# The gram of sample pairs in 64-column tiles, and copies that write runs of consecutive elements

## The diff under test

One gram matmul now takes two samples: 53 stationary columns (both samples' slots but the first) against 52 moving ones, in a 64-column tile. The two blocks of the result that belong to one sample each are kept, the two mixed ones are not. Half as many matmuls are left. A unit is now 8 quadruples, so a group has eight units instead of four. Because the wanted blocks of a pair lie in different rows, the copy of a unit is three ScalarE instructions: one takes the second sample's columns in all 117 rows, a semaphore wait follows, and two take the first sample's columns of each tile. The copies into `ET` and `G` run through their elements in another order: the innermost loop follows neighbours in the destination, and strides in PSUM.

```diff
-TILE_COLS = 32
-ROWS = (NJ - 1) * TILE_COLS + NF
-UNIT_P = 16
+PAIR = 2
+TILE_COLS = 64
+PROWS = PAIR * SLOTS - 1
+ROWS = TILE_COLS + PROWS
+UNIT_P = 8
...
 def et_slots(u):
-            return ET[:, NQ * t:NQ * (t + 1), :, s:s + n].rearrange("d q j f -> d f j q")
+            return ET[:, NQ * t:NQ * (t + 1), :, s:s + n]
 def t_rows(g, u):
-            return bank[...][:, 0:n * P].rearrange("d (f j q) -> d f j q", f=n, j=NJ)
+            return bank[...][:, 0:n * P].rearrange("d (f j q) -> d q j f", f=n, j=NJ)
...
 gram:
-                        for j in range(NJ):
-                            r0 = TILE_COLS * j
+                        for t in (0, 1):
+                            pair = ET[:, p, PAIR * t:PAIR * (t + 1), :]
+                            r0 = TILE_COLS * t
                             last = nc.tensor.matmul(
-                                bank[b][r0:r0 + NF, k * NF:(k + 1) * NF], ET[:, p, j, 1:], ET[:, p, j, 0:NF],
+                                bank[b][r0:r0 + PROWS, k * PAIR * NF:(k + 1) * PAIR * NF].rearrange(
+                                    "m (j f) -> m j f", j=PAIR),
+                                pair.rearrange("d j s -> d (j s)")[:, 1:], pair[:, :, 0:NF],
                                 start=True, stop=True, tile_position=(0, r0))
...
 order of the units on TensorE and ScalarE:
-                gram(g, [0]); transposes; gram(g, [1]); ... gram(g, (2, 3))
+                gram(g, [0, 1]); transposes; gram(g, [2, 3]); ... gram(g, range(4, GUNITS))
...
 copy_picked:
-                nc.scalar.activation(ET[:, :, :, s:s + n].rearrange("d p j f -> d f j p"),
-                                     bank[b][:, 0:n * GROUP].rearrange("d (f j p) -> d f j p", f=n, j=NJ),
+                nc.scalar.activation(ET[:, :, :, s:s + n],
+                                     bank[b][:, 0:n * GROUP].rearrange("d (f j p) -> d p j f", f=n, j=NJ),
 copy_gram:
+                    src = bank[b][0:ROWS, 0:UNIT_P * PAIR * NF].rearrange("m (k j f) -> m j f k", k=UNIT_P, j=PAIR)
+                    out = G[0:ROWS, :, UNIT_P * u:UNIT_P * (u + 1)]
                     wait_full(act, "G", g, u)
-                    nc.scalar.activation(G[0:ROWS, :, UNIT_P * u:UNIT_P * (u + 1)].rearrange("m f k -> m k f"),
-                                         bank[b][0:ROWS, 0:UNIT_P * NF].rearrange("m (k f) -> m k f", k=UNIT_P),
-                                         ACT.Copy).then_inc(bank_empty[b], 1)
+                    nc.scalar.activation(out, src[:, 1, :, :], ACT.Copy).then_inc(block_copied, 1)
+                    act.wait_ge(block_copied, GUNITS * g + u + 1)
+                    for r0 in (0, TILE_COLS):
+                        last = nc.scalar.activation(out[r0:r0 + NF, :, :], src[r0:r0 + NF, 0, :, :], ACT.Copy)
+                    last.then_inc(bank_empty[b], 1)
```

More of the change, by code:

```diff
@@ L107, in bank_of @@
         return (T0, T1, G0, G1)[u]
-    return {"G": (G0, G1, G0, G1), "ZT": (T0, T1), "L1": (H0, H1B), "L2": (H0, G1), "L3": (G1,)}[kind][u]
+    return {"G": (G0, G1) * (GUNITS // 2), "ZT": (T0, T1), "L1": (H0, H1B), "L2": (H0, G1), "L3": (G1,)}[kind][u]
 def group_uses(g):
@@ L115, in group_uses @@
     more = g + 1 < NGROUP
-    out = uses("T", [NT, NT + 1]) + uses("G", [0]) + uses("T", [NT + 2]) + uses("G", [1])
+    out = uses("T", [NT, NT + 1]) + uses("G", [0, 1]) + uses("T", [NT + 2]) + uses("G", [2, 3])
     out += uses("T", [NT + 3, NT + 4])
     out += uses("PICK", [0], g + 1) if more else []
-    out += uses("G", [2, 3]) + uses("L1", [0, 1]) + uses("GT", range(NGT))
+    out += uses("G", range(4, GUNITS)) + uses("L1", [0, 1]) + uses("GT", range(NGT))
     out += uses("PICK", [1], g + 1) if more else []
@@ L222, in build @@
         bank_empty = [sem(f"bank_empty{b}") for b in range(8)]
+        block_copied = sem("block_copied")
         h2_first = sem("h2_first")
@@ L268, in copy_dots @@
                         src = bank[b][NP * a:NP * (a + 1), k * P:(k + 1) * P].rearrange(
-                            "p (j f) -> p j f", j=NJ)
-                        last = copy(Z[NP * a:NP * (a + 1), :, OFF[s + a]:OFF[s + a] + NF - s - a],
-                                    src[:, :, s + a:NF])
+                            "p (t x) -> p t x", t=2)[:, :, 0:PAIR * SLOTS].rearrange("p t (k f) -> p t k f", k=PAIR)
+                        last = copy(Z[NP * a:NP * (a + 1), :, OFF[s + a]:OFF[s + a] + NF - s - a].rearrange(
+                            "p (t k) f -> p t k f", t=2), src[:, :, :, s + a:NF])
                 last.then_inc(bank_empty[b], 1)
@@ L275, in et_slots @@
             t, (s, n) = u // NT, TRUNS[u % NT]
-            return ET[:, NQ * t:NQ * (t + 1), :, s:s + n].rearrange("d q j f -> d f j q")
+            return ET[:, NQ * t:NQ * (t + 1), :, s:s + n]
         def t_rows(g, u):
             n = TRUNS[u % NT][1]
-            return bank[bank_of(("T", g, u))][:, 0:n * P].rearrange("d (f j q) -> d f j q", f=n, j=NJ)
+            return bank[bank_of(("T", g, u))][:, 0:n * P].rearrange("d (f j q) -> d q j f", f=n, j=NJ)
         @block.sync
@@ L510, in _ @@
                 transpose_rows(g, (NT, NT + 1))
-                gram(g, [0])
+                gram(g, [0, 1])
                 transpose_rows(g, [NT + 2])
-                gram(g, [1])
+                gram(g, [2, 3])
                 transpose_rows(g, (NT + 3, NT + 4))
@@ L516, in _ @@
                     pick(g + 1, 0)
-                gram(g, (2, 3))
+                gram(g, range(4, GUNITS))
                 if more:
@@ L565, in copy_gram @@
                     b = bank_of(("G", g, u))
+                    src = bank[b][0:ROWS, 0:UNIT_P * PAIR * NF].rearrange("m (k j f) -> m j f k", k=UNIT_P, j=PAIR)
+                    out = G[0:ROWS, :, UNIT_P * u:UNIT_P * (u + 1)]
                     wait_full(act, "G", g, u)
-                    nc.scalar.activation(G[0:ROWS, :, UNIT_P * u:UNIT_P * (u + 1)].rearrange("m f k -> m k f"),
-                                         bank[b][0:ROWS, 0:UNIT_P * NF].rearrange("m (k f) -> m k f", k=UNIT_P),
-                                         ACT.Copy).then_inc(bank_empty[b], 1)
+                    nc.scalar.activation(out, src[:, 1, :, :], ACT.Copy).then_inc(block_copied, 1)
[3 more added lines that the diff above has]
+                    last.then_inc(bank_empty[b], 1)
             def group(g, more):
                 copy_rows(g, [NT])
-                copy_gram(g, [0])
+                copy_gram(g, [0, 1])
                 copy_rows(g, [NT + 2])
-                copy_gram(g, [1])
+                copy_gram(g, [2, 3])
                 copy_rows(g, [NT + 4])
@@ L580, in group @@
                                      ET[:, :, :, 0].rearrange("d p j -> d j p"), ACT.Copy).then_inc(x_hi_ready, 1)
-                copy_gram(g, (2, 3))
+                copy_gram(g, range(4, GUNITS))
                 if more:
```

## The computation

```python
e = jnp.stack([tbl_0[ids[:, 0]], ..., tbl_25[ids[:, 25]]], axis=1)     # 2048 x 26 x 128
sd = jnp.einsum('bfd,bd->bf', sparse_values, dense_features)
ss = jnp.einsum('bfd,bgd->bfg', sparse_values, sparse_values)
iu, ju = jnp.triu_indices(26, k=1)
z = jnp.concatenate([dense_features, sd, ss[:, iu, ju]], axis=1)
h = jnp.concatenate([z, r_dense_features], axis=1)                     # 607 columns
h = jnp.maximum(h @ W_top1 + b_top1, 0.0)                              # 512
h = jnp.maximum(h @ W_top2 + b_top2, 0.0)                              # 256
y = h @ W_top3
```

## Where the time went without the edit

| what | before |
|---|---|
| time, median of 3 runs (lowest to highest) | 446.85 us (442.83 to 452.8) |
| time of the profiled execution | 443.44 us |
| its span | 441.6 us |
| TensorE matmuls / weight loads, busy | 354.8 us (80%) / 329.7 us (75%) |
| VectorE, ScalarE, GpSimd, busy | 271.3, 217.9, 246.8 us |
| gram matmuls (L400): records, busy, idle before them | 4096, 54.0 us, 39.4 us (34.9 of it "issue") |
| gram copies (L567) | 32, 908 ns each |
| copies into `ET` on ScalarE (L548, L557) | 80, 1025 and 1143 ns each |
| chain that ended last, TensorE / ScalarE / issue / VectorE | 54% / 17% / 13% / 12% |

### One profiled run, no edit

One profiled execution on the slowest core, in us unless ns is written; L12 is line 12 of the kernel. 1 busy time (PEld: TensorE's weight loads), 2 busy tenths in 40 slices (PEclk: granted clock), 3 DMA queues, 4 the chain that ended last, 5 costly groups with the idle time before them and its releaser, 6 DMA issues.

```text
span 441.6 us, 14778 instructions
## 1 busy us (share of the span) xinstructions
PE 354.8 (80%) x6410; PEld 329.7 (75%) x6410; DVE 271.3 (61%) x769; ACT 217.9 (49%) x428; POOL 246.8 (56%) x260
## 2 busy tenths in 40 slices
PE   0875588988699988988599888989789965999767
PEld 0865478976698877987499867987688855998665
DVE  3899792676548754766546646678547735374223
ACT  3365424545283555546265543736474542645552
POOL 5777077777777777777576374756757472000000
PEclk9989978999999999999989989999999998899989
DMA  7967743323333324234323143333333232000000
GB/s 200 345 196 220 98 88 89 80 75 92 70 94 70 91 80 96 79 77 91 84 60 75 39 91 70 79 72 71 79 76 78 58 88 52 0 1 2 5 1 2
DMA packets 27522, 36.58 MB, mean 83 GB/s; under 512 B 8505, under 2 KB 21441, under 8 KB 27457
## 3 DMA queue, kind: packets, MB, share of 16 engines
q1 hardware_dynamic: 17984, 17.70, 16.8%
q0 software_dynamic: 8192, 16.79, 15.9%
q10 hardware_dynamic: 1280, 1.13, 0.8%
HBM read 35.59 MB, written 0.01 MB: 81 GB/s over the span
## 4 chain that ended last, share of the span: by engine, by line
PE 54%; ACT 17%; issue 13%; DVE 12%; DMA 3%; SPq 0%; DVEq 0%
PE bank_E L364 22%; PE bank_G L400 12%; ACT shared L584 9%; DVE onehot L677 7%; PE bank_T L383 4%; ACT ET L548 4%; DMA rows<-in_rows 3%; PE bank_H L414 3%; ACT h1T_hi L607 2%; PE bank_H L449 2%; PE bank_H L383 2%; PE bank_H L471 2%; DVE table_lo L761 2%; DVE shared L730 2%; PE bank_G L471 2%
## 5 line engine op out<-in xcount | busy, mean ns | idle before, releaser
L346 POOL DMA_INDIRECT E<-in_tbl,idx x256 | 246.6, 963 | 120.9 <-issue 74.5
L677 DVE TENSOR_SCALAR onehot<-rows,vid 128x256 fp32r<-128x256 int32 x640 | 194.8, 377 | 59.7 <-PE bank_E L364 51.9
L364 PE MATMUL bank_E<-onehot,table_hi 128*128 128x256 f32 x640 | 169.0, 300 | 30.3 <-DVE table_lo L761 21.2
L364 PE MATMUL bank_E<-onehot,table_lo 128*128 128x256 f32 x640 | 163.9, 292 | 1.2 <-issue 1.2
L364 PEld LDWEIGHTS bank_E<-onehot,table_hi 128*128 128x128 f32 x640 | 128.7, 201 | 31.7 <-DVE table_lo L761 22.7
L364 PEld LDWEIGHTS bank_E<-onehot,table_lo 128*128 128x128 f32 x640 | 129.2, 202 | 3.3 <-issue 3.3
L400 PE MATMUL bank_G<-ET 128*26 128x26 f32 x4096 | 54.0, 194 | 39.4 <-issue 34.9
L557 ACT ACTIVATE ET<-bank_E 128x512 f32<-128x512 f32 x40 | 45.7, 1143 | 74.8 <-PE bank_E L364 74.6
L400 PEld LDWEIGHTS bank_G<-ET 128*26 128x26 f32 x4096 | 45.3, 105 | 47.9 <-issue 43.8
L567 ACT ACTIVATE shared<-bank_G 122x416 f32<-122x416 f32 x32 | 29.1, 908 | 72.5 <-PE bank_G L400 70.0
L548 ACT ACTIVATE ET<-bank_T 128x512 f32<-128x512 f32 (+1 forms) x40 | 37.5, 1025 | 2.5 <-PE bank_T L383 2.5
(11 more groups left out here) (73 smaller groups left out, 379.6 us busy)
## 6 DMA issues: line engine op xcount, KB each, us to landing
rows<-in_rows SPq DMA_DIRECT2D x80, 128.0 KB, 3.4
shared<-in_tbl SPq DMA_DIRECT2D x10, 512.0 KB, 4.8
E<-in_tbl,idx POOLq DMA_INDIRECT x256, 2.5
dense<-in_dense SPq DMA_DIRECT2D x8, 128.0 KB, 3.3
E<-in_w1p ACTq DMA_DIRECT2D x1, 768.0 KB, 8.6
shared<-in_w SPq DMA_DIRECT2D x1, 512.0 KB, 3.8
E<-in_w1a ACTq DMA_DIRECT2D x1, 256.0 KB, 10.2
shared<-in_w1b SPq DMA_DIRECT2D x1, 256.0 KB, 2.7
```

The source lines that it names most:

```text
L346: pool.indirect_dma_start(out=E[:, tile % ETILES, table, :], out_offset=None, in_=gathered_tables[table], in_offset=bass.IndirectOffsetOnA ...
L364: last = nc.tensor.matmul(bank[bank_of(("PICK", g, unit))][:, half * GROUP:(half + 1) * GROUP], part[:, k, c * D:(c + 1) * D], onehot[:, n ...
L677: last = nc.vector.tensor_scalar(onehot[:, n % RING, c, :], rows_sb[n % ROWRING][:, :], vid[:, c:c + 1], None, op0=ALU.is_equal)
```

## Timing with the edit

New time over old: 0.911, so faster.

The changed kernel takes 402.43 us (median of 4 runs, 401.93 to 402.74) against 444.84 us for the kernel before in the same measurement (442.44 to 452.8): a ratio of 0.911, 95% interval 0.907 to 0.915. The span of the profiled execution fell from 441.6 to 400.3 us.

The account below looks back on a forecast made before the run. The prediction took TensorE to set the end of each group's gram stretch, with stalls ahead of ScalarE's gram copies. Less 23 us for the gram and less 4 for the ET copies gave less 27, to 420 us, range 402 to 442.

Parts of the forecast that it names:

- the gain lies in the stalls: Gram stretch of each group: TensorE's stalls come with the instruction count and mostly go; gram from 93 to about 70 us.
- the matmuls' own time stays about as before: Gram matmuls on TensorE: 52 columns cost about 60 ns alone, 30 where two tiles overlap; some 60 us in all.
- The strongest rival: Gram: 64-column tiles don't overlap, a record takes 60 ns, gram 123 us, time near 470 us; slower in all 0.12.
- ScalarE's three copies keep step: Gram copies: three instructions of about 0.33 us, near 1 us for each of 64 units, about 64 us, in step with TensorE.
- the copies into ET give 4 us: Copies into ET, 1160 ns with strided writes: new order wins half or nothing; one or two a group on the chain, less 4 us.

## Afterwards

### Why the prediction was right in its direction and 18 us too high

The forecast was 420 us, in a range of 402 to 442; the measured 402.43 us lies at its lowest edge.

**Main cause.** The kernel got faster because the gram takes half as many matmuls: TensorE had stood still for 34.9 us waiting for its next instructions, and stands still for 0.5 us now. Each of the 20 stalls of before ended 1.2 to 1.6 us after a 16 KB instruction packet had landed. With half of the gram left out, old tiles and shape kept, 4.0 us of stalls were left. With the matmul count of before put back into the changed kernel, the time was 449.0 us, all of the gain lost. In that run most of the loss was busy time (gram 109.5 us instead of 60.2) and only 4.7 us were stalls: a matmul over 53 stationary columns is slow enough for the instructions to nearly keep up. With 33 stationary columns instead, the matmuls ran faster and 15.7 us of stalls came back.

**That the gain lies in the stalls, which go with the number of instructions: right.** The gram was forecast to fall from 93 to about 70 us of busy and idle time, and went from 93.4 to 69.5. That they would mostly go was a guess from the counts; the packets show the cause.

**That the matmuls' own time stays about as before: right in size, wrong in its reason.** I took 60 us from 52 moving columns that overlap in two tiles, 30 ns a record. It is 60.2 us and 26.7 ns, but the moving columns don't set it: with 26 moving columns over the same 53 stationary ones a record took 26.2 ns, and 18.2 ns over 33. That the total came out at 60 is luck in part: 2048 records at 26.7 ns make 55 us, and the records stand further apart where the copies hold them up, 32 ns in the second half of a group. The strongest rival, 60 ns a record because the tiles don't overlap, fell.

**That ScalarE's three copies keep step: right.** They were put at near 1 us a unit and take 1.07. They grew by 35.6 us in all and cost TensorE 4.5 us of waiting. They leave no slack: in the second half of a group's gram ScalarE copies without a pause and TensorE follows it, 128 records in 4.12 us.

**That the copies into ET give 4 us: too small.** They were counted at half of the gain that a faster write could bring, because they now read with a stride. Reading PSUM with a stride did not take the gain away: a copy of turned rows went from 1160 to 686 ns, one of picked rows, in runs of two elements, from 1143 to 817 ns. The copies alone made the kernel before 443.8 - 436.46 = 7.3 us faster (ratio 0.984, 0.975 to 0.993); the whole change without them took 409.59 us, against 402.43 with them. What they held up were the transposes: TensorE waited 14 times, 5.2 us in all, for copies into `ET`, and no longer does. The Trainium skill, in "Advanced Engine Details and Errata", section "SBUF Cachelines", says that SBUF wants at least two accesses to a 16-byte line in a row; the order of the three figures, for runs of one, two and four elements of 4 bytes, agrees with it, though two in a row were not enough here for the full gain (817 ns against 686).

**The term that was left out: the picks behind the stalls, and the clock.** The forecast summed the stalls ahead of the gram and not what TensorE loses behind them. Two windows of the kernel before, ahead of them an idle 1.96 us of TensorE (length, busy us and count of each engine, granted clock, DMA share, GB/s):

```profile
262.60:264.80 2.20, 1.92 (x44) 1.86 (x45) 0.15 (x1) 0.89 (x1) 1.59 (x3) 0.52 0.26 67
264.80:267.35 2.55, 2.55 (x25) 2.42 (x27) 2.55 (x8) 0.84 (x2) 1.94 (x3) 0.74 0.20 51
```

At 0.52 TensorE runs almost wholly at 1.2 of its 2.4 GHz. The chain of the kernel before has 16 pick matmuls in the second window, which took 2.53 us; 16 of them took 1.91 us after the change, at a clock of 1.00:

```profile
264.82 2.53 PE bank_E L364 x16
```

Over the kernel the mean granted clock went from 0.961 to 0.995. All pick matmuls together (window over the whole span, L364 before and L368 after: length, matmuls' busy us and count, weight loads' busy us and count, clock, DMA share, GB/s):

```profile
0.00:441.60 441.60, 176.93 (x1280) 166.27 (x1280) 0.96 0.34 83
```

```profile
0.00:400.40 400.40, 172.36 (x1280) 160.83 (x1280) 1.00 0.37 91
```

They were busy 4.5 us less, though the change doesn't touch them. (The page's two groups of picks overlap each other, so their busy times can't be added.) Over six of the seven profiled kernels this busy time falls as the mean clock rises: 178.5 us at 0.956, 176.9 at 0.961, 175.3 at 0.969, 173.4 at 0.978, 169.5 and 168.9 at 0.992. The changed kernel, 172.4 at 0.995, lies some 3 us above that order, and no run shows why. No run changed the clock by itself either, so its share of the 4.5 us is read from profiles and not shown by an experiment.

By TensorE's rows the 41.3 us by which the span fell are then 23.9 us of the gram, 7.5 of the picks (4.5 busy; 3.0 idle, of which two stalls for issue made nearly all), 6.9 of the transposes (the 5.2 of waiting, 1.7 busy) and some 3 in smaller groups. The forecast had 23 for the first, nothing for the second, and 4 for the third.

### What to carry to other kernels

Where many small matmuls follow each other and TensorE idles for "issue", count its instructions and lay the stalls beside the landings of the instruction packets: here 256 instructions used in 2.08 us arrived no faster than every 3.3 us, and fewer, larger matmuls removed the stalls. Price a small matmul by its record and its stationary columns, not by its moving columns alone: 26 moving columns took 16.3 ns a record over 26 stationary ones in the old tiles, 18.2 over 33 and 26.2 over 53. Look also at the clock behind a stall: 16 picks took 2.53 us there instead of 1.91.

### What the runs showed of the hardware that was not expected

- A gram record of 53 stationary columns took 26.2 ns with 26 moving columns and 26.7 with 52: in this shape the second sample's columns are nearly free.
- ScalarE's copies from PSUM paid little for a read stride of 512 bytes: 686 ns for 512 elements written in runs of four, where a strided write had cost 1160, and a copy of 512 elements with long runs on both sides (`zT_hi`) took 646. VectorE's copies of the same form fell alike, from 1127 to 692 ns.
- TensorE's instructions came in packets of 256, no two less than 3.3 us apart, and each of the 20 stalls ahead of a gram matmul ended 1.2 to 1.6 us after one had landed.
